# Attention and FFN on eight cores: where a query tile's last accumulations and its normalisation are issued, and how the squares of the score bound are cut

**Profile.** How to read it: one execution, slowest core, us unless ns; L and a number is a source line. 1 busy time by engine, 2 the same in 40 slices (tenths; PEclk the granted TensorE clock), 3 DMA queues, 4 the chain that set the end, 5 groups by cost and what they waited for, 6 DMA issues and landing times. The chain is left out here.

```text
span 2220.8 us, 27045 instructions; the slowest of 8 cores (2208.8 to 2220.8 us)
## 1 busy us (share of the span) xinstructions
PE 1484.5 (67%) x8552; PEld 514.3 (23%) x8552; DVE 619.7 (28%) x878; ACT 1363.7 (61%) x1478; POOL 26.1 (1%) x35
## 2 busy tenths in 40 slices
PE   1443378858876886788588768867886666354443
PEld 0221122212322232222122222322222222121111
DVE  3333322231222123121312231232223000246555
ACT  3777167757775776667577757766765888021212
POOL 0000000000000000000000000000000000000000
PEclk9666589989997999899899989998999899676665
DMA  6222000000010001000100100010000000502011
GB/s 102 85 76 67 0 1 6 3 8 6 1 10 1 6 1 10 1 5 1 10 1 6 10 1 5 1 10 1 6 1 1 1 1 1 100 24 76 24 53 76
DMA packets 44599, 44.37 MB, mean 20 GB/s; under 512 B 34993, under 2 KB 35122, under 8 KB 44466
## 3 DMA queue, kind: packets, MB, share of 16 engines
q1 hardware_dynamic: 16162, 33.72, 4.8%
q0 software_dynamic: 28304, 8.92, 3.9%
HBM read 43.16 MB, written 8.39 MB: 23 GB/s over the span
## 5 line engine op out<-in xcount | busy, mean ns | idle before, releaser
L819 ACT ACTIVATE PT_sb<-score_ps,negB_sb 128x1024 bf16<-128x1024 f32 x1024 | 1143.3, 1117 | 369.9 <-PE score_ps L754 157.2
L752 PE MATMUL score_ps<-qT_sb,kT_sb 64*128 64x512 bf16 x1024 | 407.7, 407 | 211.8 <-ACT PT_sb L819 118.3
L768 PE MATMUL pv_ps<-PT_sb,v_sb 128*64 128x512 bf16 x1024 | 407.2, 398 | 16.4 <-ACT PT_sb L819 10.7
L754 PE MATMUL score_ps<-qT_sb,kT_sb 64*128 64x512 bf16 x1024 | 412.1, 411 | 0.0
L772 PE MATMUL pv_ps<-PT_sb,v_sb 128*64 128x512 bf16 x1024 | 408.3, 399 | 0.0
L778 PE MATMUL z_ps<-PT_sb,onesb_sb 128*64 128x512 bf16 x1024 | 394.0, 385 | 0.0
L775 PE MATMUL z_ps<-PT_sb,onesb_sb 128*64 128x512 bf16 x1024 | 394.0, 385 | 0.0
L604 PE MATMUL qkv_ps<-xhq_sb,wq_sb 128*128 128x512 bf16 x1120 | 328.6, 421 | 53.6 <-DVE kT_sb L619 26.8
L752 PEld LDWEIGHTS score_ps<-qT_sb,kT_sb 64*128 64x128 bf16 x1024 | 92.8, 94 | 598.8 <-issue 598.8
L829 DVE RECIPROCAL zb_sb<-z_ps 128x512 f32<-128x512 f32 x32 | 107.5, 3358 | 293.9 <-PE z_ps L778 256.5
L768 PEld LDWEIGHTS pv_ps<-PT_sb,v_sb 128*64 128x64 bf16 x1024 | 112.5, 110 | 202.6 <-issue 153.0
(11 more groups left out here) (80 smaller groups left out, 827.5 us busy)
## 6 DMA issues: line engine op xcount, KB each, us to landing
xtile_sb<-x SPq DMA_DIRECT2D x32, 512.0 KB, 3.9
xres_sb<-x SPq DMA_DIRECT2D x16, 512.0 KB, 7.2
out<-u_sb SPq DMA_DIRECT2D x16, 512.0 KB, 3.8
wq_sb<-wqkv POOLq DMA_DIRECT2D x24, 256.0 KB, 4.6
wout_sb<-wout POOLq DMA_DIRECT2D x1, 2048.0 KB, 21.4
win_sb<-win POOLq DMA_DIRECT2D x1, 128.0 KB, 21.4
rw_sb<-rw POOLq DMA_DIRECT2D x1, 128.0 KB, 21.2
w2b_sb<-w2b POOLq DMA_DIRECT2D x1, 128.0 KB, 21.5
```

What stands on the lines that cost most here:

```text
L752: e.matmul(o, w, r, start=True, stop=True))
L754: e.matmul(o, w, r, start=True, stop=True).then_inc(st.h, 1))
L768: a=s0, b=s1: e.matmul(o, w, r, start=a, stop=b, skip_group_check=True))
L819: e.activation(out=o, in_=i_, func=AF.Exp, bias=b, scale=0.125))
```

**Starting point.**

| | before |
|---|---|
| device time, median of 3 runs | 2227.51 us (2225.87 to 2314.3) |
| the profiled execution's own time | 2222.41 us |
| its span, slowest core | 2220.8 us |
| PE busy (TensorE matmul) | 1484.5 us, 67% |
| ACT busy (ScalarE) | 1363.7 us, 61% |
| DVE busy (VectorE) | 619.7 us, 28% |
| exponentials (L819): count, mean of one, idle of ACT before them | 1024, 1117 ns, 369.9 us |
| reciprocals (L829): count, mean of one | 32, 3358 ns |

**Task.**

```python
h = (x - mu) * rsqrt(var + 1e-05) * ln_gamma + ln_beta     # x: (4, 4096, 1024)
q, k, v = split(h @ w_qkv + b_qkv)                          # 16 heads of 64
attn = softmax(q @ k.T / sqrt(64))                          # per batch entry and head
x = layernorm(x + (x + (attn @ v) @ w_out + b_out))
s = x @ Win + bin_                                          # 64 columns
g = sum_h(relu(s[..., None] * W1 + b1) * W2) + b2           # inner width 16
x = layernorm(x + (x + g @ Wout + bout))
```

**Change tried.** At a query tile's end inside a subgroup, the next tile's first scores are issued ahead of the old tile's last two accumulations; the two generator steps come after these accumulations and ahead of the reciprocal and the product. For the last tile of a subgroup the same function runs with nothing issued ahead of it, so there only the generator steps and the normalisation change places. In the bound, one square of 2,048 columns replaces four of 512.

```diff
--- before.py
+++ after.py
@@ -669,16 +669,14 @@
                 (kT_sb[:, kbase:kbase + 2048], 1),
                 (kT_sb[:, kbase + 2048:kbase + 4096], 2)]
         for (srcq, ci) in srcs:
+            sc.wait("vector", st, last_sq_read[0])
+            v_sq = sc.v(lambda e, o=sq_sb[:], a=srcq:
+                        e.tensor_tensor(o, a, a, op=AluOpType.mult))
+            sc.wait("tensor", sv, v_sq)
             sc.wait("tensor", sv, state["last_qkv_evac"])
             acc = nmax_sb[:, ci + 4:ci + 5]
             tgt = nmax_sb[:, ci:ci + 1]
             for n4 in range(4):
-                if n4 == 0:
-                    sc.wait("vector", st, last_sq_read[0])
-                v_sq = sc.v(lambda e, o=sq_sb[:, n4 * 512:n4 * 512 + 512],
-                            a=srcq[:, n4 * 512:n4 * 512 + 512]:
-                            e.tensor_tensor(o, a, a, op=AluOpType.mult))
-                sc.wait("tensor", sv, v_sq)
                 def mk(o, w, r):
                     def f(e):
                         ins = e.matmul(o, w, r, start=True, stop=True)
@@ -688,8 +686,7 @@
                 sc.t(mk(qkv_ps[:], onesb_sb[:],
                         sq_sb[:, n4 * 512:n4 * 512 + 512]))
                 t_nm = st.inc()
-                if n4 == 3:
-                    last_sq_read[0] = t_nm
+                last_sq_read[0] = t_nm
                 sc.wait("vector", st, t_nm)
                 if n4 == 0:
                     v_r = sc.v(lambda e, o=tgt, i_=qkv_ps[:]:
@@ -779,6 +776,20 @@
                       skip_group_check=True).then_inc(st.h, 1))
         return st.inc()
 
+    def finish_qt(h, pqt, hit):
+        sc.wait("tensor", ss, h["exp_done"][NKT - 1])
+        for j in (NKT - 2, NKT - 1):
+            h["pvz_done"][j] = emit_pvz(pqt, j, hit, h["exp_done"])
+        if gen is not None:
+            next(gen, None)
+            next(gen, None)
+        zbh = zb_sb[:]
+        sc.wait("vector", st, h["pvz_done"][NKT - 1])
+        sc.v(lambda e, o=zbh, i_=z_ps[:]: e.reciprocal(o, i_))
+        dst = attnT_sb[:, p * T_OWN + pqt * 512:p * T_OWN + pqt * 512 + 512]
+        h["norm_v"] = sc.v(lambda e, o=dst, a=pv_ps[:], b=zbh:
+                           e.tensor_tensor(o, a, b, op=AluOpType.mult))
+
     first_of_sg = True
     for qt in range(NQT):
         it = len(it_hist)
@@ -790,6 +801,9 @@
         if first_of_sg:
             sc.wait("scalar", sv, state["v_negB"][sg])
             first_of_sg = False
+        if qt >= 1:
+            finish_qt(it_hist[it - 1], qt - 1, it - 1)
+        it_hist.append(dict(exp_done=exp_done, pvz_done=pvz_done, norm_v=0))
         for kt in range(NKT):
             if kt + 1 < NKT:
                 if kt + 1 >= 2:
@@ -821,21 +835,7 @@
             exp_done.append(s_exp)
             if gen is not None and kt % 2 == 0:
                 next(gen, None)
-        sc.wait("tensor", ss, exp_done[NKT - 1])
-        for j in (NKT - 2, NKT - 1):
-            pvz_done[j] = emit_pvz(qt, j, it, exp_done)
-        zbh = zb_sb[:]
-        sc.wait("vector", st, pvz_done[NKT - 1])
-        sc.v(lambda e, o=zbh, i_=z_ps[:]: e.reciprocal(o, i_))
-        dst = attnT_sb[:, p * T_OWN + qt * 512:p * T_OWN + qt * 512 + 512]
-        norm_v = sc.v(lambda e, o=dst, a=pv_ps[:], b=zbh:
-                      e.tensor_tensor(o, a, b, op=AluOpType.mult))
-        it_hist.append(dict(exp_done=exp_done,
-                            pvz_done=[pvz_done[j] for j in range(NKT)],
-                            norm_v=norm_v))
-        if gen is not None:
-            next(gen, None)
-            next(gen, None)
+    finish_qt(it_hist[-1], NQT - 1, len(it_hist) - 1)
 
 
 def p34(sc, L):
```

**Effect.** The kernel now needs 4.4% less time.

| | before | after |
|---|---|---|
| device time, median | 2225.49 us (8 runs, 2222.53 to 2314.3) | 2127.47 us (8 runs, 2124.31 to 2128.88) |
| ratio, 95% interval | | 0.9559, 0.9549 to 0.957 |
| the profiled execution's own time | 2222.41 us | 2124.31 us |
| its span, slowest core | 2220.8 us | 2122.8 us |
| idle of ScalarE before the exponentials | 369.9 us | 294.8 us |

The change takes 98 us off, 4.4%. In some executions one die ran at a lower clock; the comparisons leave these out, and where few are left the interval is wide.

What follows compares the result with a forecast made beforehand. ScalarE and TensorE were taken as nearly balanced inside a subgroup, the gain lying in the stops at query tiles' ends. 63 us at 21 ends plus 3 in the last subgroup, about 66, gave 2162 us, range 2128 to 2194.

Steps and rivals of the forecast that it cites:

- main mechanism: Query tile's end: the generator's copy ahead of the reciprocal takes roughly 4 us from the projections' and the scores' path.
- the normalisation is then the next limit: Tile's end: delayed normalisation holds the new tile's first accumulation; ScalarE still idles some 3 us, 5 among V projections.
- the ends between subgroups: Subgroups' own ends: the same VectorE work in another order, so little change.
- one exponential covers the last accumulations: Query tile's end: one exponential, half of 2.33 us, covers the old tile's last accumulations.
- the last subgroup: Last subgroup, with no generator: about 1 us gained at each of three ends.
- The strongest rival to the forecast: Delayed normalisation holds the first accumulation; only the covered exponential is won, 28 us, giving 2200 us; within 2%: 0.21.
- the inner ends: Three tile ends in each of seven subgroups with a generator: about 3 us back at each, 63 us.
- the squares: Bound steps: squares keep their 1.7 us in one piece and should stay hidden, a step every second key tile: 0.

**Why the prediction was right in its main mechanism and short in its size.**

The forecast was 2162 us (2128 to 2194), a gain of 66 us; measured were 2127.47 us, 98 us less than before and half a microsecond beyond the range. The direction was right; three terms were too small, and one credited part brought nothing. "Inner end" below is the stop of ScalarE at a query tile's end inside a subgroup, measured from the tile's last exponential to the start of the next tile's seventh; a K, V or Q end is one among projections of that kind.

**The main cause, shown.** At a query tile's end the copy that empties the projections' only PSUM buffer used to stand on VectorE behind a reciprocal of 3.36 us and a product of 0.69 us. TensorE, working in order, then stood 3.83 us before the next projections, with the next scores behind them. With nothing but the generator's two steps moved ahead of the normalisation the kernel took 2132.2 us: 94 of the 98 us. That edit leaves TensorE's order as it was and changes VectorE's alone. The 21 inner ends of the seven subgroups with a generator fell from 316.2 to 236.5 us. The Trainium skill, "PSUM — Partial Sum Buffer", section "Engine vs sequencer instructions", says that VectorE's queue is strictly first in, first out; the timelines agree, since the copy's data were there and it ran only behind the product.

**Right in part: the normalisation is then the next limit.** I expected the new tile's first accumulation to wait for the delayed product, and ScalarE so to idle some 3 us at an end (5 us among V projections). The accumulation does wait, 27.2 us in all. With the reciprocal cut to one column this wait vanished and the changed kernel fell from 2127.5 to 2070.8 us (one execution), in ends at every place where a normalisation stands. But at a K or Q end ScalarE still idles 4.3 us, of which only 1.1 went with the reciprocal, and at a V end 5.6, of which 1.5 went; the rest is waits for scores that stand behind accumulations and projections. Nearly as much in all came from the ends between subgroups, 3.3 us at each of seven: there the last maximum of the bound still stands behind the reciprocal and the product after the change.

**Wrong: that one exponential covers the last accumulations.** Issuing the next scores ahead brought nothing. Alone it left the time at 2226.1 us (0.9995 of the kernel before): ScalarE did two exponentials early and then idled 5.34 us for the third, whose scores stood behind the same copy. On top of the moved steps the 21 ends came to 240.1 us, against 236.5 with the steps alone: the four exponential buffers fill, the fifth exponential waits for the first accumulation, and this for the product. The scores put in front delay the last accumulations a little, and the normalisation with them: at K and Q ends the reciprocal starts 3.5 us after the last exponential, against 3.3 with the steps alone. For the last subgroup, which has no generator, the same part was to win 3 us and won 0.2. The strongest rival to the forecast (only the covered exponential is won, 2200 us) had it the wrong way round.

**Too small: the inner ends, 63 us predicted, 76.2 measured.** I took 3 us for each of 21 ends, from one Q end (two idle stretches of ScalarE, 2.81 and 3.15 us, less 3 us that should stay) and one V end (8.08 less 5). The Q ends gave back 3.1 us, the price that I had, but the V ends 3.8 and the K ends 4.0. I had read no K end. Its second stretch was longer; timeline of the kernel before:

```profile
530.73 1.04 PE L604 MATMUL qkv_ps<-xhq_sb,wq_sb 128*128 128x512 bf16 x4
...
536.13 1.86 PE L604 MATMUL qkv_ps<-xhq_sb,wq_sb 128*128 128x512 bf16 x4 [3.83 <-DVE kT_sb L619]
...
538.75 2.33 ACT L819 ACTIVATE PT_sb<-score_ps,negB_sb 128x1024 bf16<-128x1024 f32 x2 [4.12 <-PE score_ps L754]
```

The wait for the copy is the same 3.83 us at both ends. But the four matmuls behind it took 1.86 us here, with a granted clock of 0.50, and 1.02 us at the Q end that I had read, still with 1.00. That is 0.84 of the 0.97 us between the 4.12 and the 3.15 us. What stayed was also more than the 3 and 5 us expected (4.3 and 5.6), but so was what stood there before: to the seventh exponential ScalarE idled 7.5 us at a Q end, 8.3 at a K end and 9.4 at a V end, since a third stretch of some 1.1 us (0.5 at V ends) followed the two that I had added up.

**Too small: the squares, 0 predicted.** I argued that a bound step comes only every second key tile, so a square has time. The page of the kernel before held a sign against it:

```profile
L684 PE MATMUL qkv_ps<-xh_tile,onesb_sb 128*128 128x512 bf16 x96 | 43.3, 451 | 64.6 <-DVE xh_tile L680 64.6
```

TensorE stood still for 64.6 us before the bound's matmuls, all of it waiting for squares; with the single square 6.5 us of that are left. Inside a tile exponentials cover nearly all of such a wait. Nothing covers it in two places: in the first subgroup's bound, before any exponential (42.2 to 35.4 us), and at the last two bound steps of each subgroup, which run between subgroups. And a little is lost inside the tiles as well: the attention outside its first bound and its tile ends took 1096.0 to 1096.5 us in the three kernels that have the single square and 1099 us or more in the four that have not. The single square alone brought the kernel to 2195.8 us, 1.3% faster. The parts don't add between subgroups, where its gain and that of the moved steps overlap (below). On top of the moved steps and scores the single square is worth 6.7 us in the first bound, 4.2 between subgroups and 3.5 in the rest, 14.4 us of span.

**Too small: the ends between subgroups.** I expected them to change little, as the same work of VectorE stands there in another order. They fell from 156.6 to 144.7 us; the moved steps alone brought them to 149.4, the single square alone to 143.0.

**The sum.** Predicted 63 + 3 = 66; by the traces 76.2 (inner ends) + 0.2 (last subgroup) + 11.9 (between subgroups, forecast as little) + 6.8 (first bound) + 3.4 (rest of the attention, with the squares forecast as 0) + 0.2 - 1.3 (before and after it) = 97.4 us of span.

**What to carry to other kernels.**

Where two kinds of work share an in-order engine, put the short operation that frees a buffer for another engine ahead of the long one whose result is needed later; the trace shows the place as a wait on a short copy that itself starts at the end of something long. Issuing work earlier wins nothing when the same later wait still ends the stretch: look for the wait that ends last, here the fifth exponential's, not the first gap. And call work hidden only after looking at where the work that hides it is missing, before the first tile and at the seams, and at whether the profile shows another engine waiting for it.

**What the runs showed of the hardware that was not expected.**

TensorE's clock took part. In the kernel before, the four matmuls of a half block at a K end took 1.04 us ahead of the 3.83 us wait and 1.86 us behind it (the rows at 530.73 and 536.13 above).

Busy times by stretch at a Q, a K, a V and a subgroup's end, before and then after (start:end, length, busy us of PE, PEld, DVE, ACT and POOL with the instructions of each, then the granted clock as a share of full speed, the DMA engines' share, GB/s):

```profile
627.00:637.00 10.00, 6.17 (x28) 1.58 (x26) 5.31 (x4) 4.46 (x4) 0.00 (x0) 0.84 0.00 0
530.00:541.00 11.00, 7.17 (x30) 1.76 (x26) 4.84 (x4) 4.39 (x4) 0.00 (x0) 0.72 0.00 0
579.00:590.00 11.00, 6.53 (x26) 1.75 (x24) 5.16 (x4) 3.82 (x4) 0.00 (x0) 0.69 0.00 0
686.00:701.00 15.00, 5.28 (x18) 1.44 (x18) 7.08 (x11) 3.84 (x6) 0.00 (x0) 0.58 0.00 1
```

```profile
599.00:609.00 10.00, 7.26 (x43) 2.40 (x42) 5.55 (x4) 6.87 (x7) 0.00 (x0) 1.00 0.01 2
510.00:521.00 11.00, 8.26 (x51) 2.65 (x50) 5.55 (x4) 7.50 (x7) 0.00 (x0) 1.00 0.00 0
555.00:567.00 12.00, 9.46 (x62) 3.50 (x62) 5.91 (x6) 8.17 (x8) 0.00 (x0) 1.00 0.01 2
651.00:666.00 15.00, 6.77 (x29) 1.95 (x28) 6.12 (x8) 5.54 (x8) 0.00 (x0) 0.77 0.00 1
```

Before, the clock fell to the lower of its two levels (1.2 of 2.4 GHz) for a part of every inner end, after TensorE had stood still for 3.8 us (K, Q) or 4.5 us (V). After the change it stays at the upper level (1.00) at the three ends shown, and at 161 of the 168 inner ends of all cores; it still falls between subgroups, where TensorE waits for the bound, and in the last subgroup. So a stall that was cut cost more than its idle time: matmuls behind it ran at half speed. At a K end that came to 0.84 us, as read above; how much of the 76 us it is in all, the runs don't separate. The Trainium skill, "TensorE: Matmul & The Clock Gate", section "What's actually happening", calls the lower clock the default and says that activity lifts it; the rows agree.
